# Decoder layer with routed experts: fourteen expert blocks ahead of the last scatters, and expert weights split in the rounds and reread

**Profiler page.** The page is one execution under the profiler, slowest core; times in us unless marked ns, Lnnn a source line. Parts: engine busy times, 40 slices in busy tenths (PEclk is TensorE's granted clock), DMA queues, the critical chain, the costliest instruction groups (busy, mean ns, idle before and its releaser), DMA issues.

```text
span 731.2 us, 14768 instructions
## 1 busy us (share of the span) xinstructions
PE 615.5 (84%) x5570; PEld 444.4 (61%) x5570; DVE 484.2 (66%) x864; ACT 289.8 (40%) x534; POOL 280.6 (38%) x333
## 2 busy tenths in 40 slices
PE   0379999999999999999999999999862289999700
PEld 0256576776767767767677676666552167888600
DVE  2555577777877777877778777775665285555345
ACT  3341444435435355254442543434340153333304
POOL 1323132433334333433333333422233567667524
PEclk9766899999999999999999999989955599999955
DMA  8300400013311010111101101120008955556396
GB/s 271 107 23 15 146 27 16 17 46 101 123 39 37 25 28 23 39 39 25 30 22 43 35 24 28 28 69 24 16 9 303 320 167 162 162 155 174 117 335 211
DMA packets 39543, 65.46 MB, mean 90 GB/s; under 512 B 16009, under 2 KB 16394, under 8 KB 39314
## 3 DMA queue, kind: packets, MB, share of 16 engines
q1 hardware_dynamic: 33842, 49.36, 21.9%
q0 software_dynamic: 5632, 15.16, 6.2%
HBM read 41.75 MB, written 24.64 MB: 91 GB/s over the span
## 4 chain that ended last, share of the span: by engine, by line
PE 81%; DVE 5%; DMA 3%; issue 2%; ACT 2%; SPq 2%; POOL 0%; ACTq 0%; DVEq 0%; POOLq 0%
PE banks L226 15%; PE banks L228 14%; PE banks L227 14%; PE banks L1032 7%; PE banks L996 4%; PE banks L1006 4%; PE banks L1059 3%; PE banks L1016 2%; PE banks L1055 2%; PE banks L1086 2%; PE banks L1253 2%; PE banks L1044 2%; PE banks L1227 2%; PE banks L1026 2%; PE banks L1022 2%
## 5 line engine op out<-in xcount | busy, mean ns | idle before, releaser
L783 DVE TENSOR_REDUCE row_max<-banks 100x16 fp32r<-100x1600 f32 x32 | 58.2, 1820 | 18.8 <-PE banks L1016 18.8
L226 PE MATMUL banks<-w_qkv_hi,xT_hi 128*100 128x512 f32 (+1 forms) x128 | 46.4, 362 | 16.5 <-ACT route_r L486 16.5
L226 PE MATMUL banks<-ew_hi,xsT_hi 128*128 x128 | 54.1, 423 | 3.6 <-DVE ew_lo L766 2.7
L842 DVE RECIPROCAL recip<-banks 128x400 f32<-128x400 f32 x16 | 42.5, 2657 | 14.2 <-PE banks L1086 14.2
L227 PE MATMUL banks<-ew_lo,xsT_hi 128*128 x128 | 51.1, 400 | 0.0
L228 PE MATMUL banks<-ew_hi,xsT_lo 128*128 x128 | 51.0, 399 | 0.0
L693 POOL TENSOR_TENSOR k_parts<-qk,k_parts 100x128 fp32r<-100x128 f32 x32 | 17.5, 568 | 87.2 <-ACT k_parts L486 87.2
L605 ACT ACTIVATE probs<-banks 100x800 f32<-100x800 f32 x64 | 50.1, 836 | 2.1 <-PE banks L1026 1.2
L632 ACT ACTIVATE ys<-ys,gate 128x512 f32<-128x512 f32 x32 | 23.2, 724 | 64.9 <-DVE ys L978 59.5
L743 POOL DMA_INDIRECT yt_rows<-ys,target x32 | 36.0, 1125 | 29.2 <-ACT ys L632 24.8
L684 POOL TENSOR_TENSOR rot_c<-qk,cos_t 100x640 f32<-100x640 f32 x16 | 25.5, 1592 | 56.6 <-DVE qk L867 38.2
(11 more groups left out here) (209 smaller groups left out, 1726.5 us busy)
## 6 DMA issues: line engine op xcount, KB each, us to landing
xs<-xg_rows SPq DMA_DIRECT2D x32, 264.0 KB, 3.0
ew_in<-in_w_exp SPq DMA_DIRECT2D x5, 1024.0 KB, 10.6
xg_rows<-w_landing SPq DMA_DIRECT2D x8, 528.0 KB, 3.0
xT_in<-in_xT SPq DMA_DIRECT2D x16, 200.0 KB, 2.6
xin<-in_x SPq DMA_DIRECT2D x16, 200.0 KB
w_landing<-in_w_exp SPq DMA_DIRECT2D x3, 1024.0 KB, 9.1
first<-yt_rows SPq DMA_DIRECT2D x12, 256.0 KB, 5.5
second<-yt_rows SPq DMA_DIRECT2D x12, 256.0 KB, 5.7
```

Of the source, the lines that this page charges most:

```text
L226: nc.tensor.matmul(out, a_hi, b_hi, start=first, stop=False)
L783: return v.reduce_max(dst, scores4.rearrange("q s (j k) -> q s j k", j=J), AX_X)
L842: v.reciprocal(xrecip[:], G[0][:, 0:XC * T]).then_inc(xrecip_done, 1)
```

**Old kernel.**

| what | value |
|---|---|
| time, median of 3 runs | 731.88 us (727.36 to 740.22) |
| the profiled execution's own time | 733.07 us |
| its span in the profile | 731.2 us |
| TensorE busy (matmul) | 615.5 us, 84% |
| VectorE busy | 484.2 us, 66% |
| ScalarE busy | 289.8 us, 40% |
| GpSimd busy | 280.6 us, 38% |
| transfers | 65.46 MB, mean 90 GB/s |

**Reference program.**

```python
x = _layernorm(x + _L0_attn_ref(x, ...))
x = _layernorm(x + _L0_xattn_ref(x, ctx_512, ...))
x = _layernorm(x + _L0_ffn_ref(x, ...))
...
logits = jnp.einsum('td,ed->te', xf, gate_w)
top_w, top_i = jax.lax.top_k(logits, TOPK)
top_w = jax.nn.softmax(top_w.astype(jnp.float32), axis=-1).astype(x.dtype)
...
y = jnp.einsum('td,edo->eto', xf, expert_w) + expert_b[:, None, :]
out = jnp.einsum('te,eto->to', gates, y)
```

**Modification.**

- The last round (19) is taken off; the routing work of batch 15 runs between blocks 0 to 3.
- A first plan, from the counts of the first fourteen batches (`SAFE`), gives 14 whole blocks (`EARLY`), which need neither pads nor the last two batches. A second plan, made behind block 3, gives the other 18; their row loads wait for all scatters and pads.
- The pads follow batch 13. They are 384 rows for each expert in place of 256, and go from device memory to device memory.
- Expert weights are split in rounds 6 to 13: one expert per round is loaded (1 MB), its high part made by ScalarE, its low part by VectorE in four pieces, and both are stored to `ew_rows` in device memory (2 MB). From the end of the rounds on all eight are loaded from there; 2 ahead of the pads, 6 behind them.
- The buffers of attention stand in another order, so that experts come in as they fall free. The first product waits for experts 0 to 5, and all from the second flag on for 6 and 7.

The diff, cut to its core:

```diff
+SAFE = B - 2
+EARLY = -(-(2 * SAFE * T - E * (BLK - 1)) // BLK)
+LATE = NBLK - EARLY
+SEGS = 2 * E + 1
+PADS = 3 * BLK
+SPLIT_FROM = 6
+AHEAD = 6
...
+        raw_part = [w_landing[:, n * KC * D:(n + 1) * KC * D] for n in (1, 2)]
+        high_part = w_landing[:, 3 * KC * D:4 * KC * D].bitcast(F32R)
...
-        ew_lo = sb("ew_lo", [P, E, KC, D], F32R)
-        ew_hi = sb("ew_hi", [P, E, KC, D], F32R)
-        raw = [w_landing[:, (e + 1) * KC * D:(e + 2) * KC * D].rearrange("p (c d) -> p c d", c=KC) for e in range(3)]
-        raw += [ew_in[:, E - 1 - e] for e in range(3, E)]
+        ew = sb("ew", [P, E, 2, KC, D], F32R)
...
+                def split_experts(e):
+                    if 0 < e <= E:
+                        sp.wait_ge(ew_low, KC * e)
+                        for n, part in enumerate((high_part, raw_part[(e - 1) % 2])):
+                            sp.dma_start(ew_rows[e - 1][:, n * KC * D:(n + 1) * KC * D], part.bitcast(F32)).then_inc(ew_saved, 16)
+                    if e + 1 < E:
+                        if e >= 1:
+                            sp.wait_ge(ew_saved, 32 * e)
+                        sp.dma_start(raw_part[(e + 1) % 2].rearrange("p (c d) -> p c d", c=KC), chunked(w_exp[e + 1])).then_inc(ew_raw[(e + 1) % 2], 16)
...
+                    if it >= SPLIT_FROM - 1:
+                        split_experts(it - SPLIT_FROM)
...
-                    if it == 5:
-                        for e in range(3):
-                            sp.dma_start(raw[e], chunked(w_exp[e])).then_inc(ew_loaded[e % 4], 16)
-                sp.wait_ge(kv_done, B)
-                sp.dma_start(raw[3], chunked(w_exp[3])).then_inc(ew_loaded[3], 16)
-                sp.wait_ge(fill_ready, 1)
+                sp.wait_ge(ew_saved, 32 * E)
+                sp.dma_start(bias, b_exp.rearrange("e d -> (e d)").unsqueeze(0).to_broadcast([P, E * D])
+                             .rearrange("p (e d) -> p e d", e=E)).then_inc(gate_loaded, 16)
+
+                def load_expert(e):
+                    sp.dma_start(ew[:, e].rearrange("p s c d -> p (s c d)").bitcast(F32), ew_rows[e]).then_inc(ew_loaded[e // AHEAD], 16)
+
+                sp.wait_ge(kv_ready, B)
+                sp.wait_ge(k_split, 2 * B)
+                sp.wait_ge(q_split, B)
+                load_expert(0)
+                load_expert(1)
+                sp.wait_ge(fill_ready, 2)
                 for e in range(E):
-                    row = sp.value_load(fill_at[:, e:e + 1], min_val=0, max_val=SPARE - 2 * BLK)
-                    sp.dma_start(xg_rows[bass.ds(row, 2 * BLK), :].rearrange("(f p) r -> p f r", p=P),
-                                 blank).then_inc(padded, 16)
+                    row = sp.value_load(fill_at[:, e:e + 1], min_val=0, max_val=SPARE - PADS)
+                    sp.dma_start(xg_rows[bass.ds(row, PADS), :], blank_c).then_inc(padded, 16)
+                sp.wait_ge(wo_done, B)
+                sp.wait_ge(pv_done, 2 * B)
+                for e in range(2, 5):
+                    load_expert(e)
+                sp.wait_ge(x1_ready, B)
+                sp.wait_ge(xq_done, B)
+                load_expert(5)
+                sp.wait_ge(stx_done, B)
+                load_expert(6)
+                load_expert(7)
...
-                sp.wait_ge(ew_split, 2)
-                sp.dma_start(bias, b_exp.rearrange("e d -> (e d)").unsqueeze(0).to_broadcast([P, E * D])
-                             .rearrange("p (e d) -> p e d", e=E)).then_inc(bias_loaded, 16)
-
-                def load_expert(e):
-                    sp.dma_start(raw[e], chunked(w_exp[e])).then_inc(ew_loaded[e % 4], 16)
-
                 sp.wait_ge(wxo_done, B)
-                sp.wait_ge(ew_high, 4)
-                load_expert(4)
-                load_expert(5)
                 sp.wait_ge(plan_ready, 2)
                 for n in range(2):
-                    sp.wait_ge(scattered[n], 16 * B)
-                sp.wait_ge(padded, 16 * E)
-                sp.wait_ge(spare_cleared, 16)
+                    sp.wait_ge(scattered[n], 16 * SAFE)
                 for i in range(NBLK):
+                    if i == EARLY:
+                        sp.wait_ge(plan_ready, 4)
+                        for n in range(2):
+                            sp.wait_ge(scattered[n], 16 * B)
+                        sp.wait_ge(padded, 16 * E)
+                        sp.wait_ge(spare_cleared, 16)
                     load_rows(i)
-                    if i == 2:
-                        load_expert(6)
-                        load_expert(7)
...
+                        copy_x2T(e)
+                        copy_logits(e)
+                    if 0 <= it - SPLIT_FROM < E:
+                        act.wait_ge(ew_raw[it % 2], 16 * ((it - SPLIT_FROM) // 2 + 1))
+                        act.wait_ge(ew_saved, 32 * (it - SPLIT_FROM))
+                        copy(high_part, raw_part[it % 2]).then_inc(ew_high, 1)
...
+                act.wait_ge(ew_loaded[0], 16 * AHEAD)
+                copy(columns[:, 3:4], minus_one).then_inc(ew_there, AHEAD)
                 turned_high(0)
                 for i in range(NBLK):
                     if i + 1 < NBLK:
                         turned_high(i + 1)
-                    if i + 4 < E:
-                        high_expert(i + 4)
+                    if i == 0:
+                        copy_x2T(B - 1)
+                    if i == 1:
+                        copy_logits(B - 1)
+                    if i == 2:
+                        top_gate(B - 1)
...
+                    if e >= SAFE:
+                        pool.wait_ge(padded, 16 * E)
...
+                pool.wait_ge(ew_there, AHEAD)
+                pool.wait_ge(ew_loaded[1], 16 * (E - AHEAD))
+                nc.gpsimd.memset(columns[:, 3:4], 0.0).then_inc(ew_there, E - AHEAD)
                 for i in range(NBLK):
+                    if i + 2 == EARLY:
+                        pool.wait_ge(plan_ready, 4)
                     if i + 2 < NBLK:
                         base(i + 2)
+                    if i == 3:
+                        send_rows(B - 1)
...
-                        v.tensor_scalar(x2_rows[e % 2][:, 0:D], summed_y[:], ymoments[:, 0:1], yrstd[:], ALU.subtract, ALU.mult)\
-                            .then_inc(x2_ready, 1)
+                        second_norm(e)
+                    if d == B - 1:
+                        plan_early()
...
-                    if e == B - 2:
+                    if e == SAFE - 1:
                         dve.wait_ge(fill_done, 1)
                         v.tensor_copy(fill_at, FILLED[0:1]).then_inc(fill_ready, 1)
+                        v.tensor_scalar(settled, SETTLED[0:1], 1.0 - BLK, None, ALU.add).then_inc(fill_ready, 1)
+                    low_chunk(it, 1)
                     if live(a):
...
+                def low_chunk(it, k):
+                    if 0 <= it - SPLIT_FROM < E:
+                        part = raw_part[it % 2][:, k * D:(k + 1) * D]
+                        dve.wait_ge(ew_high, it - SPLIT_FROM + 1)
+                        v.tensor_tensor(part.bitcast(F32R), part, high_part[:, k * D:(k + 1) * D].bitcast(F32), ALU.subtract).then_inc(ew_low, 1)
...
+                second_norm(B - 1)
                 dve.wait_ge(plan_ready, 2)
                 low_rows(0)
                 for i in range(NBLK):
+                    if i + 1 == EARLY:
+                        dve.wait_ge(plan_ready, 4)
                     if i + 1 < NBLK:
                         low_rows(i + 1)
                     dve.wait_ge(y_done, i + 1)
                     dve.wait_ge(based, i + 1)
                     v.tensor_tensor(ys[i % 4][:], Y[i % 3], ys[i % 4][:], ALU.add).then_inc(y_summed, 1)
-                    if 4 <= i + 4 < E:
-                        low_expert(i + 4)
+                    if i == 1:
+                        find_experts(B - 1)
+                    if i == 2:
+                        find_slots(B - 1)
+                    if i == 3:
...
+                        if k == KC // 2 and e == SAFE - 1:
+                            pe.wait_ge(counted, SAFE + 1)
+                            mm(FILLED, everyone[0:KR], counts[0:KR], start=True, stop=True)
+                            mm(SETTLED, everyone[0:T], counts[0:T], start=True, stop=True).then_inc(fill_done, 1)
+                            pe.wait_ge(fill_ready, 2)
...
-                for it in range(B + DEPTH):
+                for it in range(B + DEPTH - 1):
                     step(it)
-                pe.wait_ge(counted, B + 1)
-                pe.wait_ge(fill_ready, 1)
-                mm(TOTAL, everyone[0:T], counts[0:T], start=True, stop=True).then_inc(total_done, 1)
+
+                def count_all():
...
+                    if i == EARLY:
+                        pe.wait_ge(plan_ready, 4)
                     e = pe.value_load(plan[0:1, 0, i:i + 1], min_val=0, max_val=E - 1)
-                    pe.wait_ge(ew_split, e + 1)
+                    pe.wait_ge(ew_there, e + 1)
                     pe.wait_ge(xst_split, i + 1)
```

(153 more changed lines are left out.)

184 lines of the change are left out of this document (72 added, 112 removed).

**Forecast.** The prediction took TensorE's chain of waits as the bound, with one queue's transfers ahead of the first block. From 731.9 us, -3 at the end and +6 in the rounds gave 735 us, no change, between 713 and 750.

**Outcome.** New time over old: 1.0375, so slower.

| | before | after |
|---|---|---|
| time, median of 5 runs | 731.88 us | 755.22 us (753.99 to 765.11) |
| ratio, 95% interval (the two medians give 1.032) | | 1.0375 (1.0332 to 1.0417) |
| the profiled execution's own time | 733.07 us | 765.11 us |
| its span in the profile | 731.2 us | 763.3 us |
| TensorE busy (matmul) | 615.5 us | 624.7 us |

By the medians the change made the kernel 23 us slower. The profiled execution is the slowest of the five: 8 us of its span (by that much round 4 begins later) are a granted TensorE clock of 0.57 in place of 0.83 from 80 to 100 us and of 0.83 in place of 1.00 in the 20 us behind, before the first expert is split; the other runs of the changed kernel lie 8 to 11 us lower, so times inside later stretches are compared, not places in the span.

A forecast was written before the change was run, and what follows sets the result against it.

The forecast's parts named there:

- the rounds: Rounds in which ScalarE copies one expert: +8 us over eight rounds, less what later slack absorbs, taken as +6 us.
- the end: From the last output projection through the blocks: first block near 582 or about 575 us, change -3 us.
- the reload would refill the pause: Before the first block: 19.1 MB of pads and experts in one queue take 56 us, so it starts near 582.
- a copy on ScalarE would show by 1 us a round: Between logits and maxima: of a 1.9 us expert copy about 1 us shows in each of eight rounds; +6 taken.
- larger packets: In the reload ahead of the first block: they may bring its start to about 575 us.
- the splits that the blocks lose: In the blocks: early splits gone, about 4 us, against the last batch's routing and longer plan, about the same.
- The strongest way to slower: Half-rate pads put the first block some 15 us later, splits cost 1.5 us a round: about 757; slower, chance 0.20.

**Why the prediction was wrong.**

The kernel went from 731.9 to 755.2 us; 735 were forecast, no change, with 750 as the upper bound. It is slower because the expert weights, split in the rounds, sent to memory and loaded again ahead of the first block's rows, cost 44.8 us, and what is left of the change without them is a gain of half of that. With the splitting left out the changed kernel takes 739.1 us, with the reload of six experts cut from 12.6 to 0.8 MB 728.9, with both 710.5: 44.8 us less, and 22.5 us under the kernel before, part of which is the splitting and loading that the kernel before still does itself. Two terms of the forecast's sum failed, each by about 10 us: the rounds (+6 forecast, 16.2 measured) and the end (3 us better forecast, about 7 worse measured). Either alone would have left the time within the range.

**That the reload would refill the pause: right.** The forecast put 19.1 MB of pads and weights behind the counts of batch 13 in one queue, ahead of the first block's rows, at 344 GB/s: 56 us. Measured: the pads are issued at 551.6 and the rows land at 608.0, 56.4 us later. The rate wasn't uniform, about 300 GB/s while the pads ran and 427 for the weights. The Trainium skill, "HBM Reference", Specifications, gives about 425 GB/s to a core that streams alone; the weights' stretch agrees. "DMA: Bandwidth & Descriptors", Queues, rings and completion order, in the Trainium skill has each transfer engine take a queue's descriptors in ring order; the trace agrees, with 31.55 us for rows that otherwise land in 2.8. That the bytes ahead of the rows and the moment at which they begin set the pause was shown twice: the short reload cut it to 7.1 us with all pads in place, and issuing three experts 12 us earlier, ahead of the pads, took 13.4 us off the time.

**That a copy on ScalarE would show by 1 us a round, +6 in all: mis-sized.** This is the first step that failed. The copy's length came out, 1.9 us estimated and 1.91 measured, though the row that the estimate names, 836 ns for 800 columns, gives 2.1 in proportion, and the forecast doesn't say what it took off; and TensorE waits 0.90 us for the maxima behind the copy. But the forecast stopped at the first wait that it could name and then deducted for slack. It put VectorE's four pieces of 0.68 us each at nothing, without a reason; they add 0.77 us a round, most of a second wait of 0.93 us in TensorE's timeline. And the copy alone cost 1.18 us, more than its own gap, since 0.20 us of the second wait stay without the pieces. With the pieces left out a round takes 31.06 us, with the copy gone too 29.88, with both in 31.83: 1.95 us, and with 0.07 more that the changed kernel has in every round, 16.2 us for eight rounds in place of 6. Slack to absorb it wasn't there: without the splitting TensorE is busy for 249.95 of 250 us, and the table by stage of the kernel before could have told it, with 199.94 of 200:

```profile
200.00:400.00 200.00, 199.94 (x2144) 141.89 (x2143) 155.89 (x278) 87.73 (x178) 72.39 (x96) 1.00 0.12 32
```

**That the end would come out 3 us better: wrong by about 10.** This is the second step that failed. The forecast let the first product start when the queue is through, and hoped for larger packets; the 19.1 MB took the 56 us all the same, and the first product starts 2.8 us after the rows have landed, so the pause grew by 3.4 us (31.7 to 35.1). The forecast also set the splits that the blocks lose against the longer plan and the last batch's routing, about 4 us each; measured, the blocks grew by 3.3 us (108.3 to 111.6). The splits did go: for them three blocks of the kernel before took about 4.3 us each in place of 3.2. But the second plan, sixteen operations on VectorE in a row, left TensorE idle for 3.75 us, and the block behind it, at a granted clock of 0.54, took 5.54 us, 2.3 more than usual; the last batch's routing came on top with about 0.4. Round 17, in which the counts are now taken, is 1.1 us longer (28.46 against 27.33); which wait makes it so was not traced. The terms, 16.2 + 3.4 + 3.3 + 1.1, give 24.0 us; the medians differ by 23.3, and the two profiled executions by 32.1, of which 8 are the low clock at the start.

**The strongest way to slower, 757 us:** its time was nearly met, and its 1.5 us a round came closer than the sum's. Its other half, pads at half the rate that hold the first block up by 15 us, did not happen: the transfers ran at about 300 GB/s with the pads and the pause grew by 3.4 us. That its sum came out near the time is luck.

**What to carry to other kernels.**

Where one engine is busy without a gap, work moved to the others "beside it" isn't free: ask of each new operation what stands next in its own engine's order, and price every wait behind it, not the first alone. And to take a dependence off the path is worth only what the next resource allows: count the bytes that now stand ahead of the freed work in its queue, from the moment at which they can begin. Here beginning a third of them 12 us earlier gave back 13 of the 23 us lost.

**What was not expected of the hardware.**

While the pads were copied from device memory to device memory, all transfers together went at about 300 GB/s (283 and 321 in the two stretches); the eight pads, 6.5 MB, took 25.6 us from the first issue to the last landing. The weights' load in large pieces behind them went at 427, with the transfer engines about as busy (0.98 and 1.00). And behind the pause that the second plan leaves, 3.75 us in one profiled execution and 3.76 in another, TensorE's granted clock was 0.54 in the first and 1.00 in the second. And the 24 MB by which experts are loaded and stored in the rounds, with the transfer engines 0.35 busy, took no time from them once the engines' own work was left out: 29.88 us a round, as in the rounds without such transfers.
